# Last tile summed by contiguous additions with GpSimd's help, second MLP layer with h1 stationary, third layer as one VectorE product and sum

## The diff under test

- Step owners of the very last tile go from `SVSVSVSS` to `SVSVSVVV`: ACT writes 12 rows and not 20, DVE treats 20 fields and not 12, and adds them onto four rows in turn and not two.
- The rows of the last tile were summed by two DVE reductions. Now GpSimd adds four rows onto four, DVE adds contiguously in three instructions (512, 256 and 128 elements), and DVE, no longer ACT, does the ReLU.
- PE forms the column sums of tiles 0 to 2 ahead of that of tile 3. The filling products are changed from float32 128x128 ones (`keep_warm`) to products of 512 columns (`keep_busy`), and placed otherwise.
- Second MLP layer: `h1[:, k, :]` is the stationary operand (64 columns) and `wt2` moves (256 columns); the result is 64 rows x 256. The bias is added by a product with a row of ones, issued early.
- Third MLP layer: one DVE instruction does ReLU, product with `wt3` (repeated for 64 rows) and sum; the output is a column, 64 partitions of one value.

```diff
-LAST_OWNER = [TILE_OWNER] * (TILES - 1) + ["SVSVSVSS"]
+LAST_OWNER = [TILE_OWNER] * (TILES - 1) + ["SVSVSVVV"]
-WARM = (10, 4, 1, 3)
+WARM = (10, 4, 1, 2, 1)
...
-    out = nc.dram_tensor("out", [1, ROWS], f32, kind="ExternalOutput").ap()
+    out = nc.dram_tensor("out", [ROWS, 1], f32, kind="ExternalOutput").ap()
...
+        def accs_of(u, j):
+            return HB if (u, j) == (UNITS - 1, TILES - 1) else ACCS
...
+        h2_ps = free[2][0:ROWS, 0:MLP2]
...
# GpSimd, behind all its other work
+            first, n = tile_rows(UNITS - 1, TILES - 1)
+            pool.wait_ge(scaled_done, scaled_to(UNITS * STEPS))
+            nc.gpsimd.tensor_tensor(scaled_rows[:, first + HB:first + 2 * HB, :], scaled_rows[:, first + HB:first + 2 * HB, :],
+                                    scaled_rows[:, first + 2 * HB:first + 3 * HB, :], ALU.add).then_inc(pair_added, 1)
...
# TensorE, behind its last step
+            def keep_busy(n):
+                for _ in range(n):
+                    nc.tensor.matmul(free[1][:, :], f1_hi[:, 0:FEATS], f1_hi[:, f1_block(1)], start=True, stop=True)
...
-                keep_warm(WARM[2], free[1])
+                keep_busy(WARM[2] if k % 2 else 0)
             pe.wait_ge(z2_copied, UNITS - 1)
-            keep_warm(WARM[3], free[1])
-            sum_columns(UNITS - 1, range(TILES))
+            sum_columns(UNITS - 1, range(TILES - 1))
+
+            pe.wait_ge(scaled_done, scaled_to(TAIL_STEP + 3))
+            pe.wait_ge(macs, macs_to(TAIL_STEP + 3))
+            nc.tensor.matmul(h2_ps, ones_sb[:, :], bt2_sb[:, :], start=True, stop=False)
+            keep_busy(WARM[3])
+            sum_columns(UNITS - 1, [TILES - 1])
+            keep_busy(WARM[4])
             pe.wait_ge(z2_copied, UNITS)
             for part in range(2):
                 for k in range(part, K1, 2):
...
                 done.then_inc(h1_ready, 1)
-
-            pe.wait_ge(scaled_done, scaled_to(UNITS * STEPS))
-            pe.wait_ge(macs, macs_to(UNITS * STEPS))
-            for k in range(K1):
+            keep_busy(WARM[4])
+            for n, k in enumerate([0, 2, 1, 3]):
                 pe.wait_ge(h1_by[BY[k % 2]], k // 2 + 1)
-                for m in range(K2):
-                    done = nc.tensor.matmul(h2_ps[m], wt2_sb[:, k, m * P:(m + 1) * P], h1[:, k, :],
-                                            start=(k == 0), stop=(k == K1 - 1))
...
-            for k in range(K2):
-                pe.wait_ge(h2_by[BY[k]], 1)
-                done = nc.tensor.matmul(row_ps, wt3_sb[:, k:k + 1], h2[:, k, :], start=(k == 0), stop=(k == K2 - 1))
-            done.then_inc(row_ready, 1)
+                done = nc.tensor.matmul(h2_ps, h1[:, k, :], wt2_sb[:, k, :], start=False, stop=(n == K1 - 1))
+            done.then_inc(h2_ready, 1)
...
# VectorE, the sum of the last tile
-                dve.wait_ge(scaled_done, scaled_to(UNITS * STEPS) - LATE_ROWS // HALF)
-                add_rows(scaled_rows[:, first + n, :], first, n - LATE_ROWS, slice(0, FEATS))
-
-                dve.wait_ge(scaled_done, scaled_to(UNITS * STEPS))
-                dve.wait_ge(last_sum_done, len(AT_LAST_0) + 1)
-                add_rows(sums[:, u % 2, j, :], first + n - LATE_ROWS, LATE_ROWS + 1, slice(0, FEATS))
+                dve.wait_ge(pair_added, 1)
+                done = len(AT_LAST_0)
+                for rows_left in (HB, HB // 2):
+                    nc.vector.tensor_tensor(scaled_rows[:, first:first + rows_left, :],
+                                            scaled_rows[:, first:first + rows_left, :],
+                                            scaled_rows[:, first + rows_left:first + 2 * rows_left, :],
+                                            ALU.add).then_inc(last_sum_done, 1)
...
+                nc.vector.tensor_tensor(sums[:, u % 2, j, :], scaled_rows[:, first, :], scaled_rows[:, first + 1, :],
+                                        ALU.add).then_inc(last_sum_done, 1)
...
+                nc.vector.tensor_scalar(relu2[:, u % 2, j, :], sums[:, u % 2, j, :], 0.0, None,
+                                        ALU.max).then_inc(end_relu_done, 1)
...
# ScalarE and VectorE, the end
-            nc.scalar.activation(h2[:, 0, :], h2_ps[0], ACT.Relu,
-                                 bias=bt2_sb[:, 0:1]).then_inc(h2_by["act"], 1)
-            act.wait_ge(row_ready, 1)
-            nc.scalar.copy(y_row[:, :], row_ps).then_inc(row_copied, 1)
...
-            nc.vector.tensor_scalar(h2[:, 1, :], h2_ps[1], bt2_sb[:, 1:2], 0.0,
-                                    ALU.add, ALU.max).then_inc(h2_by["dve"], 1)
+            nc.vector.scalar_tensor_tensor(relu1[0:ROWS, 0:MLP2], h2_ps, 0.0, wt3_sb[:, :], ALU.max, ALU.mult,
+                                           accum_out=y_col[:, :]).then_inc(y_done, 1)
```

More of the change, by code:

```diff
@@ L56 @@
 MLP1, MLP2, DENSE = 512, 256, 16
-K1, K2 = MLP1 // P, MLP2 // P
+K1 = MLP1 // P
 F1_EARLY = 8
@@ L85 @@
 LAST_POOL = [1, 2]
-LAST_DVE = [0, 3]
 AT_LAST_0 = [11, 14, 17, 20]
 AT_LAST_RELU = 30
-LATE_ROWS = 2 * HB
 LAST_SLOTS = [TILES + j for j in range(TILES - 1)] + [0]
@@ L156, in build_program @@
     wt2 = given("wt2", [MLP1, MLP2])
-    bt2 = given("bt2", [P, K2])
-    wt3 = given("wt3", [P, K2])
-    out = nc.dram_tensor("out", [1, ROWS], f32, kind="ExternalOutput").ap()
+    bt2 = given("bt2", [1, MLP2])
+    wt3 = given("wt3", [ROWS, MLP2])
+    ones = given("ones", [1, ROWS])
+    out = nc.dram_tensor("out", [ROWS, 1], f32, kind="ExternalOutput").ap()
     xt_dram = nc.dram_tensor("xt_dram", [UNITS, 2 * FIELDS, W], f32, kind="Internal").ap()
@@ L216, in build_program @@
         wt2_sb = sb("wt2_sb", [P, K1, MLP2])
-        bt2_sb = sb("bt2_sb", [P, K2])
-        wt3_sb = sb("wt3_sb", [P, K2])
+        bt2_sb = sb("bt2_sb", [1, MLP2])
+        wt3_sb = sb("wt3_sb", [ROWS, MLP2])
+        ones_sb = sb("ones_sb", [1, ROWS])
         h1 = sb("h1", [P, K1, ROWS])
-        h2 = sb("h2", [P, K2, ROWS])
-        y_row = sb("y_row", [1, ROWS])
+        y_col = sb("y_col", [ROWS, 1])
         y_ps = [ctx.enter_context(nc.psum_tensor(f"y_ps{i}", [P, W], f32)) for i in range(BANKS)]
@@ L255, in build_program @@
         last_sum_done, last_relu_done = sem("last_sum_done"), sem("last_relu_done")
+        pair_added, end_relu_done = sem("pair_added"), sem("end_relu_done")
         z2_ready, z2_copied = sem("z2_ready"), sem("z2_copied")
@@ L259, in build_program @@
         h2_ready = sem("h2_ready")
-        h2_by = {"act": sem("h2_by_act"), "dve": sem("h2_by_dve")}
-        row_ready, row_copied, out_stored = sem("row_ready"), sem("row_copied"), sem("out_stored")
+        y_done, out_stored = sem("y_done"), sem("out_stored")
         block = ctx.enter_context(nc.Block())
@@ L300, in h1_ps @@
             return (cur_ps, free[0])[k % 2][:, (k // 2) * ROWS:(k // 2 + 1) * ROWS]
-        h2_ps = [bank[:, 0:ROWS] for bank in free[1:1 + K2]]
-        row_ps = free[1 + K2][0:1, 0:ROWS]
+        h2_ps = free[2][0:ROWS, 0:MLP2]
         def f1_block(c):
@@ L373, in _ @@
             sp.dma_start(wt3_sb[:, :], wt3).then_inc(mlp_in, 16)
+            sp.dma_start(ones_sb[:, :], ones).then_inc(mlp_in, 16)
             for u in LOADED:
@@ L377, in _ @@
                     load_shifted(u)
-            sp.wait_ge(row_copied, 1)
-            sp.dma_start(out, y_row[:, :]).then_inc(out_stored, 16)
+            sp.wait_ge(y_done, 1)
+            sp.dma_start(out, y_col[:, :]).then_inc(out_stored, 16)
             sp.wait_ge(out_stored, 16)
@@ L467, in sum_columns @@
                         pe.wait_ge(relu2_done, u * TILES + LAST_POOL.index(j) + 1)
+                    elif j == 0:
+                        pe.wait_ge(last_relu_done, 1)
                     else:
-                        pe.wait_ge(last_relu_done, LAST_DVE.index(j) + 1)
+                        pe.wait_ge(end_relu_done, 1)
                     nc.tensor.matmul(turn_ps[:, j * ROWS_PT:(j + 1) * ROWS_PT], relu2[:, u % 2, j, :], sel_sb[:, :],
@@ L589, in _ @@
                         if u == 1:
-                            pe.wait_ge(mlp_in, 16 * 8)
+                            pe.wait_ge(mlp_in, 16 * 9)
                         else:
@@ L651, in _ @@
                 done.then_inc(h1_ready, 1)
-            pe.wait_ge(scaled_done, scaled_to(UNITS * STEPS))
-            pe.wait_ge(macs, macs_to(UNITS * STEPS))
-            for k in range(K1):
+            keep_busy(WARM[4])
+            for n, k in enumerate([0, 2, 1, 3]):
                 pe.wait_ge(h1_by[BY[k % 2]], k // 2 + 1)
-                for m in range(K2):
-                    done = nc.tensor.matmul(h2_ps[m], wt2_sb[:, k, m * P:(m + 1) * P], h1[:, k, :],
-                                            start=(k == 0), stop=(k == K1 - 1))
-                    if k == K1 - 1:
-                        done.then_inc(h2_ready, 1)
-            for k in range(K2):
-                pe.wait_ge(h2_by[BY[k]], 1)
-                done = nc.tensor.matmul(row_ps, wt3_sb[:, k:k + 1], h2[:, k, :], start=(k == 0), stop=(k == K2 - 1))
```

(45 more changed lines are left out.)

## The computation

```python
e = stack([tbl_f[ids[:, f]] for f in range(32)], axis=1)      # 512 x 32 x 32
prev, outs = e, []
for W in (filter_0, filter_1):                                # two layers of 128
    z = einsum('bhd,bmd->bhmd', e, prev).reshape(b, h * m, d)
    cur = relu(einsum('bpd,pn->bnd', z, W[0]))
    prev = cur
    outs.append(cur)
z = sum(concatenate(outs, axis=1), axis=-1)                   # 512 x 256
h = concatenate([z, dense_ctx], axis=1)
h = maximum(h @ W_top1 + b_top1, 0.0)                         # 272 -> 512
h = maximum(h @ W_top2 + b_top2, 0.0)                         # 512 -> 256
y = h @ W_top3                                                # 256 -> 1
```

## Baseline

| | |
|---|---|
| time, median of 3 runs (lowest to highest) | 155.02 us (153.31 to 155.58) |
| the profiled execution's own time | 153.12 us |
| its span on the slowest core (core 4) | 151.6 us |
| spans of the 8 cores | 146.2 to 151.6 us |
| PE busy in the span | 133.5 us (88%), 601 instructions |
| DVE busy | 121.5 us (80%) |
| ACT busy | 96.9 us (64%) |
| POOL busy | 110.0 us (73%) |
| chain that ended last, by engine | PE 61%, issue 15%, DVE 12%, ACT 5%, DMA 4% |

### One profiled run, no edit

One profiled execution on the slowest core, in us unless ns is written; L12 is line 12 of the kernel. 1 busy time (PEld: TensorE's weight loads), 2 busy tenths in 40 slices (PEclk: granted clock), 3 DMA queues, 4 the chain that ended last, 5 costly groups with the idle time before them and its releaser, 6 DMA issues.

```text
span 151.6 us, 2921 instructions; the slowest of 8 cores (146.2 to 151.6 us)
## 1 busy us (share of the span) xinstructions
PE 133.5 (88%) x601; PEld 109.1 (72%) x601; DVE 121.5 (80%) x323; ACT 96.9 (64%) x315; POOL 110.0 (73%) x76
## 2 busy tenths in 40 slices
PE   0588299997899799979999996899999999999894
PEld 0587188855686588748878884688888887788893
DVE  1076574758989999999999999999998899999110
ACT  3234545729887289867698884688798888790111
POOL 1777965730799984876999999598999999896000
PEclk9999956999999999999999999999999999997555
DMA  2767568110002223100022221000000000000000
GB/s 42 223 164 134 143 119 245 15 23 21 2 9 89 105 99 105 63 2 2 0 65 99 102 101 55 0 6 0 0 2 0 0 4 0 2 2 0 0 0 4
DMA packets 5811, 7.75 MB, mean 51 GB/s; under 512 B 1426, under 2 KB 2834, under 8 KB 5794
## 3 DMA queue, kind: packets, MB, share of 16 engines
q1 hardware_dynamic: 5282, 7.30, 16.3%
q0 software_dynamic: 512, 0.26, 2.1%
HBM read 7.30 MB, written 0.26 MB: 50 GB/s over the span
## 4 chain that ended last, share of the span: by engine, by line
PE 61%; issue 15%; DVE 12%; ACT 5%; DMA 4%; POOL 1%; DVEq 1%; another core or an unknown queue 0%; ACTq 0%; POOLq 0%
PE y_ps L624 14%; PE y_ps L628 13%; PE y_ps L625 13%; DVE scaled L992 6%; ACT scaled L788 3%; DMA rows<-table,index 3%; DVE z_hi L844 3%; PE turn_ps L470 3%; PE y_ps L459 2%; PE y_ps L658 2%; PE cur_ps L559 1%; PE cur_ps L557 1%; PE cur_ps L556 1%; DMA ids_sb<-ids 1%; PE turn_ps L514 1%
## 5 line engine op out<-in xcount | busy, mean ns | idle before, releaser
L788 ACT ACTIVATE scaled<-y_ps,x 128x128 f32<-128x128 f32 x260 | 72.9, 379 | 13.5 <-PE y_ps L628 12.6
L992 DVE SCALAR_TENSOR_TENSOR scaled<-y_ps,x,scaled 128x128 f32<-128x128 f32 x252 | 69.2, 342 | 7.7 <-PE y_ps L628 5.7
L433 POOL TENSOR_TENSOR scaled<-scaled 128x1024 f32<-128x1024 f32 (+3 forms) x24 | 60.3, 2514 | 4.2 <-ACT scaled L788 2.2
L624 PE MATMUL y_ps<-f_hi,cur_hi 128*128 128x512 f32 x128 | 52.0, 407 | 3.3 <-DVE scaled L992 3.1
L628 PE MATMUL y_ps<-f_hi,cur_lo 128*128 128x512 f32 x128 | 50.5, 395 | 0.0
L625 PE MATMUL y_ps<-f_lo,cur_hi 128*128 128x512 f32 x128 | 50.5, 394 | 0.0
L624 PEld LDWEIGHTS y_ps<-f_hi,cur_hi 128*128 128x128 f32 x128 | 24.5, 191 | 10.4 <-issue 5.8
L628 PEld LDWEIGHTS y_ps<-f_hi,cur_lo 128*128 128x128 f32 x128 | 24.3, 190 | 5.2
L625 PEld LDWEIGHTS y_ps<-f_lo,cur_hi 128*128 128x128 f32 x128 | 24.4, 191 | 4.6
L401 POOL TENSOR_TENSOR z_lo<-z,z_hi 128x512 fp32r<-128x512 f32 x9 | 13.6, 1520 | 11.4 <-ACT z_hi L681 11.4
L392 POOL DMA_INDIRECT rows<-table,index x16 | 16.4, 1025 | 5.0 <-issue 3.8
(11 more groups left out here) (76 smaller groups left out, 119.2 us busy)
## 6 DMA issues: line engine op xcount, KB each, us to landing
b_rows<-xt_dram SPq DMA_DIRECT2D x10, 256.0 KB
f_raw<-f SPq DMA_DIRECT2D x8, 256.0 KB, 3.5
wt_sb<-wt SPq DMA_DIRECT2D x2, 512.0 KB
w_sb<-w SPq DMA_DIRECT2D x1, 576.0 KB
a_rows<-xt_dram SPq DMA_DIRECT2D x2, 256.0 KB
rows<-table,index POOLq DMA_INDIRECT x16
xt_dram<-rows SPq DMA_DIRECT2D x4, 64.0 KB
ident<-eye SPq DMA_DIRECT2D x1, 64.0 KB, 3.9
```

The lines of the kernel that those rows point to most:

```text
L433: nc.gpsimd.tensor_tensor(t[:, :, 0:half, :], t[:, :, 0:half, :], t[:, :, n - half:n, :], ALU.add).then_inc(level_done, 1)
L624: nc.tensor.matmul(bank[:, :], hi, f1_hi[:, f1_block(c)], start=True, stop=False)
L788: mul = nc.scalar.mul(scaled_rows[:, first + r, :], y_bank(u * STEPS + q)[:, r * FEATS:(r + 1) * FEATS], x[:, u, j * FIELDS + h:j * FIELDS ...
L992: nc.vector.scalar_tensor_tensor(acc, y_bank(step)[:, r * FEATS:(r + 1) * FEATS], x[:, u, j * FIELDS + h:j * FIELDS + h + 1], acc, ALU.mul ...
```

## Expected

TensorE and a chain of small hand-overs were taken to bound the kernel's end. Terms of -0.5, +0.4, -0.7 and +0.2 were summed to about -0.6 us, giving 153.9 us, range 151.4 to 155.5.

## Timing with the edit

New time over old: 1.0442, so slower.

The changed kernel takes 160.70 us (median of 4 runs, 159.68 to 163.21) against 154.17 us (median of 4, 153.31 to 155.58) for the kernel before: ratio 1.0442, 95% interval [1.0369, 1.0514]. It is slower by 4.4%.

The account below looks back on a forecast made before the run.

Parts of the forecast that it names:

- the term for the store: Output store at the kernel's end: 64 pieces instead of one may give back 0.2 us.
- slower outcome: At the end: GpSimd's addition ends 1 us later, 64 four-byte stores land 1 us later; about 156.4 us.
- The base of the forecast: Time of the kernel before, from which about 0.6 us was taken to reach 153.9 us; not stated in the prediction.
- The sum of the last tile: Tile 3's additions, ReLU and single column sum: end near 142.6 us, some 0.5 us before 143.13.
- The second layer: Second MLP layer on TensorE, 8 instructions for 16: both forms 3.4 to 3.8 us, no gain.
- the filling product: One busy product in front of the second layer: costs 0.4 us.
- The third layer: Second layer's end to output issue: one VectorE product with sum takes 0.6 us for 1.28, saving 0.7.
- The rival of the clock: Wide busy products hold TensorE at 2.4 GHz through the end: some 2.5 us saved, near 151.9 us; chance 0.3.

## Afterwards

### Why the prediction was wrong

The prediction was 153.9 us with a range of 151.4 to 155.5; the time was 160.7 us. The main cause of the measured outcome is the store of the output: 64 values of four bytes from 64 partitions to neighbouring addresses. SyncE waits 5.5 to 6.4 us for it where it waited 0.8 to 0.9 us for the one row of 256 bytes. Put alone into the kernel before, this store makes it slower by 3.0% (ratio 1.0295, interval [1.0227, 1.0362]); taken back in the changed kernel, the time is 154.58 us beside 153.61 for the kernel before.

- **The step that failed** is the term for the store. The prediction said that 64 pieces instead of one "may give back 0.2" us. It cost about 5. Its slower outcome did name the store, with 1 us. Even there the price was a guess with no row behind it: no store in the profile before was made of four-byte pieces, so the term with the widest doubt got the smallest number and no weight in the range.
- **Not the number of pieces alone.** With the 64 four-byte pieces 512 bytes apart, SyncE waited 1.2 us and the kernel took 155.15 us; with 16 neighbours alone it waited 1.0 us. The 5 us come when 64 small writes fall into the same 256 bytes. In the slow case as in the fast one the last packet had passed 1.4 us behind the issue; the landing then came 4.9 us later in the slow case and 0.3 us later in the fast one, so the time lies between the last packet and the completion. What happens there the traces do not show.
- **The base of the forecast** does not fit its own sum. The terms were added up to -0.6 us, and 0.6 off the 155.02 us then measured for the kernel before is 154.4, not 153.9. This is small beside the miss.
- **The sum of the last tile** was expected to end 0.5 us earlier. It ended later: 8.42 us from the first column sums of unit 2 (the last but one) to the z2 copy, for 8.19 before (medians of eight cores), and the median was 8.9 with the one-row store. The 0.5 us had been read on core 4, where this stretch was 8.77 before, longer than on six of the other seven cores. GpSimd's addition took 1.27 us, for 1.35 expected, and began as expected when tile 2 was done. VectorE's three additions and ReLU took 2.02 us from 139.00 to 141.02, not 1.5: the 256- and 128-element additions still cost 0.43 and 0.29 us beside 0.69 for the 512, and there are waits between them. The last ReLU ended 7.2 us behind the first column sums on core 5 and 7.9 on cores 1, 3 and 6, for 6.4 before; the single column sum behind it then saved 0.8 to 1.0.
- **The second layer** was expected to gain nothing from half as many instructions at 1.2 GHz, with 0.4 us lost to the filling product. It took 3.6 us before and after; this held. It began 0.7 us later behind the z2 copy, not 0.4: two filling products had been put in front, not one, and without them 0.5 of the 0.7 us went.
- **The third layer** was expected to save 0.7 us. From the second layer's end to the issue of the store it is 0.68 us for 1.28: 0.6 saved. This held.
- **The rival of the clock** had TensorE at 2.4 GHz through the whole end, for 2.5 us. The clock stood at 0.50 through the first layer's late part on all eight cores. It came back late in the second layer on five of them, behind it on two, and on one it stayed at 0.50 for at least 4 us more; the layer took 3.35 to 3.68 us, for 3.62 to 3.65 before.

Without the store the change would have been worth nothing: the end ahead of it is 15.17 to 15.31 us for 14.97, 0.2 to 0.3 us longer, and the kernel with the one-row store took 154.58 us beside 153.61. That this time lies inside the forecast range would have been luck in part, since the last tile's sum and the filling products both came out against the forecast. The ratio of 1.0442 is about 6.8 us on 154.2; the waits of SyncE on seven cores explain 4.7 to 5.5 of it and the longer end 0.2 to 0.3. The 1 to 2 us that remain are not settled. The time is that of the slowest core, and the landing differs between cores (6.0 to 11.2 us in the profiled execution), which may be part of them; no run shows it.

The Trainium skill, "DMA: Bandwidth & Descriptors", section "Specifications", says that a write below 512 bytes is done by read-modify-write. No run here shows the read-modify-write itself. Small size alone did not bring out the late landing: four-byte writes 512 bytes apart landed in 1.7 us. The Trainium skill, on the same page, section "Rules for kernel authors", warns that a strided or non-contiguous last dimension becomes one descriptor for each element. The trace is in line with that for values spread over partitions: 80 packets for the column of 64 and 2 for the row.

### What to carry to other kernels

The last store of a kernel is wholly on its path, so count its pieces and look where they land: a result left as one value per partition was cheap to compute here, and 5 us dearer to store than one row, more than all the arithmetic behind the second layer took. Spacing the values 512 bytes apart in memory gave nearly all of it back (a wait of 1.2 us for 0.8 to 0.9). When a term of a sum has no row of its own in the trace, give it a wide bound and let the range carry it. When several small additions replace a long reduction, price each by its own time, as not all of it shrinks with the size: 512, 256 and 128 elements took 0.69, 0.43 and 0.29 us here, not 4:2:1.

### What the runs showed of the hardware

- Issue to landing of one store of four-byte pieces, by the places of the pieces: 16 side by side 1.3 us; 64 with 512 bytes between them 1.7 us; 64 in blocks of four, 512 bytes apart, 1.8 us; 64 side by side 6.0 to 7.5 us over two kernels, with one core at 11.2 us. In the stores of 64 pieces, on the two cores of each that were looked at, the packets had passed by 1.6 us behind the issue, late landing or not; the rest is waiting for completion.
- The kernel before with this store also scattered more: 157.99 to 162.42 us in seven runs, beside 153.44 to 154.36 us for the kernel before itself on the same chip. Whether late landings on single cores or the granted clock made the scatter is not shown.
- TensorE's granted clock was at 0.50 (1.2 GHz) through the late part of the first layer on all eight cores of the changed kernel. In the kernel before it was at 0.50 through the second layer, 16 products of 64 columns, on all eight cores. In the changed kernel with the one-row store, with a 512-column product in front of each of the two late layers and 8 products of 256 columns in the second, it was back at 1.00 (2.4 GHz) before the end of that layer on seven cores of eight; without the two filling products, on four.
